# Row maxima turned and copied by ScalarE into the queries' operand, with the scores six steps behind the maxima

### Which function is being tuned?

```python
xn = _layernorm(x)                                     # x: (8, 512, 128)
q, k, v = proj(Wq, bq), proj(Wk, bk), proj(Wv, bv)     # 16 heads of width 8
attn = einsum('bhld,bhrd->bhlr', q, k) * scale
dist = clip(arange(L)[None, :] - arange(L)[:, None], -64, 8) + 64
rel = einsum('bhld,lrd->bhlr', q, dist_emb[dist]) * scale
out = softmax(attn + rel) @ v                          # then @ Wo.T + bo
s = xn @ Win + bin_                                    # 64 features
g = einsum('btmh,mh->btm', relu(s[..., None] * W1 + b1), W2) + b2
return x + attention + (g @ Wout + bout)
```

### What does the change do?

The maxima of a chunk are now stored by half of the heads and then by step, and the turn is eight matmuls of one column each, in place of two of four columns; they leave one row of 512 values per half at partitions 0 and 32 of a bank. ScalarE copies each of these two rows straight to its row of `qbd`, behind the exponential of the same step (the first chunk: ahead of the copy of the values). VectorE's copy and the transfers are gone. The maxima's row moves from row 48 to row 32 of each half, and the third part of the operand to row 33. The scores run six steps behind the maxima instead of seven, and the last chunk's turn is one step later, in step 32.

```diff
--- before.py
+++ after.py
@@ -51,7 +51,13 @@
 CB = CH // J
 PARTS = 4
 
-MROW = 3 * 2 * D
+MROW = 2 * 2 * D
+
+
+def part_row(g, a):
+
+    return 64 * g + 2 * D * a + (1 if 2 * D * a >= MROW else 0)
+
 
 
 RBEG = GQ + RIGHT
@@ -88,7 +94,7 @@
 Q_BANK, K_BANK = 0, 1
 B0 = 3
 O_BANK = 7
-AHEAD = 7
+AHEAD = 6
 VSTEP = AHEAD + LT + 1
 SUMS, TURN, OUT = range(3)
 
@@ -108,9 +114,7 @@
 
 def row_chunk(k):
 
-    if k == NPAIR - 1:
-        return NCH - 1
-    return k // GC - 1 if k % GC == 0 and GC <= k < NPAIR else None
+    return k // GC - 1 if k % GC == 0 and 0 < k <= NPAIR else None
 
 
 def ring_banks(k):
@@ -122,8 +126,8 @@
 
     order = [2, Q_BANK, O_BANK, K_BANK]
     user, plan = {}, {}
-    for k in range(NPAIR):
-        for who in [("max", 2 * k), ("max", 2 * k + 1)] + ([("row", row_chunk(k))] if row_chunk(k) is not None else []):
+    for k in range(NPAIR + 1):
+        for who in ([("max", 2 * k), ("max", 2 * k + 1)] if k < NPAIR else []) + ([("row", row_chunk(k))] if row_chunk(k) is not None else []):
             bank = next(b for b in order if b in ring_banks(k))
             plan[who] = bank, user.get(bank)
             user[bank] = who
@@ -204,8 +208,7 @@
         rden = sb("rden", [P, NH])
         onorm = sb("onorm", [P, NH, D])
         oT = sb("oT", [P, P])
-        mcol = sb("mcol", [P, NCH, 2, 2, GC // 2], F16)
-        mrow = sb("mrow", [GC, 2, 2 * P], F16)
+        mcol = sb("mcol", [P, NCH, 2, GC], F16)
         rows = sb("rows", [P, H])
         s_in = sb("s_in", [P, L // 2])
         relu = sb("relu", [P, INNER, L // 2])
@@ -234,10 +237,9 @@
         b_hi = sem("b_hi")
         a_full, a_free, b_full, e_done = sem("a_full"), sem("a_free"), sem("b_full"), sem("e_done")
         p_done, o_free, s_rec = sem("p_done"), sem("o_free"), sem("s_rec")
-        w_full, w_free, o_full, o_ev = sem("w_full"), sem("w_free"), sem("o_full"), sem("o_ev")
+        w_full, c_row, o_full, o_ev = sem("w_full"), sem("c_row"), sem("o_full"), sem("o_ev")
         c_idle = sem("c_idle")
         r_full, g_step, d_out = sem("r_full"), sem("g_step"), sem("d_out")
-        d_m = [sem("d_m0"), sem("d_m1")]
         NQDMA = 12
         NG = 10
 
@@ -255,12 +257,12 @@
 
             for g in range(2):
                 for r in range(2):
-                    row = 64 * g + 2 * D * a + D * r
+                    row = part_row(g, a) + D * r
                     eng.dma_start(qbd[row:row + D, :, r], q_d[x][g, :, r].rearrange("s d q -> d s q")).then_inc(d_qbd, 16)
 
         def load_keys(eng, a, x, k0, k1, landed):
             for g in range(2):
-                row = 64 * g + 2 * D * a
+                row = part_row(g, a)
                 eng.dma_start(kst[row:row + 2 * D, :, k0:k1], k_d[x][g, :, :, k0:k1].rearrange("s r k -> r s k")).then_inc(landed, 16)
 
         def spread_heads(op, c):
@@ -298,19 +300,12 @@
                 load_keys(sp, 1, 1, 0, TA, d_kst)
                 sp.wait_ge(d_q[1], 16)
                 load_diagonal(sp, 2, 1)
-                for c in range(NCH):
-                    if c == 1:
-
-                        sp.wait_ge(d_k2[0], 16)
-                        load_keys(sp, 0, 0, TA, TW, d_kst2)
-                        load_keys(sp, 2, 0, TA, TW, d_kst2)
-                        sp.wait_ge(d_k2[1], 16)
-                        load_keys(sp, 1, 1, TA, TW, d_kst2)
-                    sp.wait_ge(w_free, c + 1)
-                    for u in range(2):
-                        dst = bass.AP(qbd, MROW * 8 * L + CH * c + 2 * GQ * u, [[64 * 8 * L, 2], [L, HG], [1, 2 * GQ]])
-                        src = bass.AP(mrow, (u * 2 + c % 2) * 2 * P, [[2 * 4 * P, 2], [2 * GQ, HG], [1, 2 * GQ]])
-                        sp.dma_start(dst, src).then_inc(d_m[c % 2], 16)
+
+                sp.wait_ge(d_k2[0], 16)
+                load_keys(sp, 0, 0, TA, TW, d_kst2)
+                load_keys(sp, 2, 0, TA, TW, d_kst2)
+                sp.wait_ge(d_k2[1], 16)
+                load_keys(sp, 1, 1, TA, TW, d_kst2)
                 for n in range(LT):
                     sp.wait_ge(o_ev, 3 * max(n, 2) + 3)
                     sp.dma_start(out[n * P:(n + 1) * P], base[:, n]).then_inc(d_out, 16)
@@ -378,7 +373,10 @@
 
                     if before:
                         what, n = before
-                        pe.wait_ge(a_free if what == "max" else w_free, n + 1)
+                        if what == "max":
+                            pe.wait_ge(a_free, n + 1)
+                        else:
+                            pe.wait_ge(c_row, 2 * n + 2)
 
                 def max_order(p):
 
@@ -441,7 +439,7 @@
                         if i >= 2:
                             pe.wait_ge(e_done, i - 1)
                         if i % LT == 0:
-                            pe.wait_ge(d_m[c % 2], 16 * 2 * (c // 2 + 1))
+                            pe.wait_ge(c_row, 2 * (c + 1))
                             pe.wait_ge(c_bqp, 2 * (SPREAD.index(c) + 1))
                     if not near(i):
                         if turn:
@@ -499,9 +497,10 @@
                     bank, before = PLAN["row", c]
                     wait_bank(before)
                     pe.wait_ge(a_free, 2 * GC * (c + 1))
-                    for n in range(2):
-                        m = nc.tensor.matmul(ps[0:GC, bank, n * P:(n + 1) * P], mcol[:, c, n].rearrange("p s u -> p (s u)"), ident16[:],
-                                             start=(n == 0), stop=True, skip_group_check=True)
+                    for u in range(GC):
+                        for s in range(2):
+                            m = nc.tensor.matmul(ps[32 * s:32 * s + 1, bank, u * P:(u + 1) * P], mcol[:, c, s, u:u + 1], ident16[:],
+                                                 start=(u == 0), stop=True, skip_group_check=True, tile_position=(0, 32 * s))
                     m.then_inc(w_full, 1)
 
                 def event(what, i):
@@ -617,8 +616,8 @@
                     if k < NPAIR:
                         if i != 0:
                             max_rel(k)
-                        if row_chunk(k) is not None and k < NPAIR - 1:
-                            row(row_chunk(k))
+                    if row_chunk(k) is not None:
+                        row(row_chunk(k))
 
                     if 0 <= i < NEXP and near(i):
                         exp_rel(i)
@@ -626,8 +625,6 @@
                     j = i - (LT + 1)
                     if 0 <= j < NEXP and j % (2 * LT) < LT:
                         values(j // (2 * LT), j % (2 * LT))
-                    if k == NPAIR - 1:
-                        row(NCH - 1)
                     if k < 2:
 
                         if k == 0:
@@ -649,14 +646,6 @@
 
             @block.vector
             def _(dve):
-                def row(c):
-                    dve.wait_ge(w_full, c + 1)
-                    if c >= 2:
-                        dve.wait_ge(d_m[c % 2], 16 * 2 * (c // 2))
-                    src = ps[0:GC, PLAN["row", c][0], 0:2 * P]
-                    nc.vector.tensor_copy(mrow[:, c % 2].rearrange("m (h x j) -> m x h j", h=HG, j=J),
-                                          src.rearrange("m (x h j) -> m x h j", h=HG, j=J)).then_inc(w_free, 1)
-
                 def event(what, i):
                     dve.wait_ge(o_full, 3 * i + 1 + what)
                     to = event_bank(what, i)
@@ -734,10 +723,8 @@
                         for n, s in enumerate((1, 0)):
                             dve.wait_ge(a_full, 2 * k + n + 1)
                             u = k % GC
-                            nc.vector.tensor_reduce(mcol[:, k // GC, u % 2, s, u // 2:u // 2 + 1], ps[:, PLAN["max", 2 * k + n][0]], AX_X, ALU.max,
+                            nc.vector.tensor_reduce(mcol[:, k // GC, s, u:u + 1], ps[:, PLAN["max", 2 * k + n][0]], AX_X, ALU.max,
                                                     negate=True).then_inc(a_free, 1)
-                            if row_chunk(k) is not None and n == (k == NPAIR - 1):
-                                row(row_chunk(k))
                         if k == 0:
                             nc.vector.scalar_tensor_tensor(out=kl[:, TA:TW], in0=ps[:, K_BANK, P:L], scalar=col(COL_BK), in1=kh[:, KL + P:KW],
                                                            op0=ALU.add, op1=ALU.subtract).then_inc(c_kl, 1)
@@ -796,10 +783,21 @@
                     nc.scalar.activation(relu[:, k], s_in[:], ACT.Relu, bias=lw[:, L_B1 + k:L_B1 + k + 1],
                                          scale=lw[:, L_W1 + k:L_W1 + k + 1]).then_inc(r_full, 1)
 
+                def row(c):
+
+                    act.wait_ge(w_full, c + 1)
+                    if c == 0:
+                        act.wait_ge(c_qbd0, 1)
+                    for s in range(2):
+                        src = ps[32 * s:32 * s + 1, PLAN["row", c][0]].rearrange("m (x h j) -> m h x j", h=HG, j=J)
+                        dst = qbd[64 * s + MROW:64 * s + MROW + 1, :, :, CH * c:CH * (c + 1)].rearrange("m s r (x j) -> m (s r) x j", j=J)
```

(6 more changed lines are left out.)

### What does the profiler show before the change?

One profiled execution on the slowest core, in us unless ns is written; L12 is line 12 of the kernel. 1 busy time (PEld: TensorE's weight loads), 2 busy tenths in 40 slices (PEclk: granted clock), 3 DMA queues, 4 the chain that ended last, 5 costly groups with the idle time before them and its releaser, 6 DMA issues.

```text
span 88.2 us, 4151 instructions; the slowest of 8 cores (87.2 to 88.2 us)
## 1 busy us (share of the span) xinstructions
PE 73.8 (84%) x1671; PEld 48.5 (55%) x1671; DVE 57.0 (65%) x122; ACT 53.9 (61%) x74; POOL 50.6 (57%) x52
## 2 busy tenths in 40 slices
PE   2998978889679989998889999888989878898430
PEld 1333544444256875677667577656657656767310
DVE  3187579997999786868898668898756631200230
ACT  2317797399777578676667694484634667764200
POOL 6970244999999999999979829998000000000000
PEclk9999999999995799999999999999999999999998
DMA  0728014585230000000000000000000000110001
GB/s 0 212 41 255 14 59 110 161 199 177 50 86 8 0 0 8 0 7 0 8 4 7 1 7 0 12 0 0 7 1 7 0 8 0 51 46 0 0 0 30
DMA packets 4161, 3.48 MB, mean 39 GB/s; under 512 B 816, under 2 KB 4016, under 8 KB 4144
## 3 DMA queue, kind: packets, MB, share of 16 engines
q1 hardware_dynamic: 3104, 2.30, 9.7%
q10 hardware_dynamic: 1040, 0.93, 4.0%
HBM read 2.23 MB, written 0.98 MB: 36 GB/s over the span
## 4 chain that ended last, share of the span: by engine, by line
PE 51%; DVE 22%; issue 14%; ACT 5%; DMA 4%; DVEq 1%; ACTq 0%
PE ps L492 13%; DVE mcol L737 13%; PE ps L400 8%; PE ps L465 5%; PE ps L418 5%; PE ps L478 4%; DMA ew<-early 4%; PE ps L453 3%; ACT prob L829 2%; DVE mrow L657 2%; PE ps L536 2%; DVE oT L669 2%; PE ps L556 1%; PE ps L522 1%; PE ps L568 1%
## 5 line engine op out<-in xcount | busy, mean ns | idle before, releaser
L737 DVE TENSOR_REDUCE mcol<-ps 128x1 f16<-128x512 f32 x64 | 41.2, 686 | 9.5 <-PE ps L418 9.1
L829 ACT ACTIVATE prob<-ps 128x1024 f32<-128x1024 f32 x32 | 32.4, 1025 | 18.3 <-PE ps L478 11.4
L492 PE MATMUL ps<-prob,vrow 128*16 128x128 f32 x512 | 17.5, 273 | 0.8 <-ACT prob L829 0.5
L276 POOL TENSOR_TENSOR bq<-bqc,m4h 128x512 f16<-128x512 f16 x16 | 16.1, 1033 | 0.0
L400 PE MATMUL ps<-kh,bd 64*128 64x24 f16 (+32 forms) x126 | 13.1, 281 | 2.6 <-DVE mcol L737 2.3
L492 PEld LDWEIGHTS ps<-prob,vrow 128*16 128x16 f32 x512 | 12.5, 97 | 2.6 <-issue 1.6
L542 PE MATMUL ps<-idle 128*128 128x512 f16 x25 | 8.1, 475 | 1.6 <-DVE idle L677 1.6
L366 POOL TENSOR_TENSOR relu<-relu 128x1024 f32<-128x1024 f32 (+2 forms) x6 | 8.7, 1454 | 1.2 <-POOL relu L362 0.5
L796 ACT ACTIVATE relu<-s_in,lw 128x256 f32<-128x256 f32 x16 | 8.9, 592 | 0.0
L465 PE MATMUL ps<-qbd,kst 64*128 64x64 f16 x224 | 8.5, 195 | 0.3 <-PE ps L465 0.3
L269 POOL TENSOR_TENSOR bd<-qnh,m8h 128x512 f16<-128x512 f16 x7 | 7.2, 1034 | 2.1 <-DVE bd L269 2.1
(11 more groups left out here) (86 smaller groups left out, 71.0 us busy)
## 6 DMA issues: line engine op xcount, KB each, us to landing
lw<-late SPq DMA_DIRECT2D x1, 440.0 KB, 4.3
base<-x SPq DMA_DIRECT2D x2, 128.0 KB, 3.4
qbd<-q_heads_hi SPq DMA_DIRECT2D x8, 32.0 KB
kst<-keys_hi ACTq DMA_DIRECT2D x4, 64.0 KB, 2.4
qbd<-mrow SPq DMA_DIRECT2D x16, 1.0 KB
out<-base SPq DMA_DIRECT2D x4, 64.0 KB, 1.6
traw<-toep_raw SPq DMA_DIRECT2D x1, 224.0 KB, 3.0
ew<-early ACTq DMA_DIRECT2D x1, 203.5 KB, 3.3
```

Source lines behind the costliest of these rows:

```text
L276: return op(to[:, b0:b1], frm.unsqueeze(3).broadcast_to(shape), m4h[:].unsqueeze(1).unsqueeze(1).broadcast_to(shape), ALU.mult)
L492: m = nc.tensor.matmul(ps_o[32 * (h % 4):32 * (h % 4) + VW, h // 4 * P:(h // 4 + 1) * P], vrow[:, rt, h], prob[:, lt % 2, rt, :, h], start ...
L737: nc.vector.tensor_reduce(mcol[:, k // GC, u % 2, s, u // 2:u // 2 + 1], ps[:, PLAN["max", 2 * k + n][0]], AX_X, ALU.max, negate=True).the ...
L829: nc.scalar.activation(dst, src, ACT.Exp, scale=SCALE).then_inc(e_done, 1)
```

### What were the times without the change?

| what | before |
|---|---|
| time, median of 3 | 89.77 us (89.44 to 90.18) |
| the profiled execution | 89.86 us, span of its slowest core 88.2 us |
| spans of the 8 cores | 87.2 to 88.2 us |
| TensorE matmul busy | 73.8 us (84%) |
| VectorE busy | 57.0 us (65%) |
| ScalarE busy | 53.9 us (61%) |
| GpSimd busy | 50.6 us (57%) |
| chain that ended last | TensorE 51%, VectorE 22% (of the span, L737 13% and the copy L657 2%), ScalarE 5% |
| granted TensorE clock | full, but a mean of 0.66 from 25 to 30 us |

### Faster or slower?

New time over old: 1.0534, so slower.

| | before | changed |
|---|---|---|
| time, median | 89.70 us (89.44 to 90.18, 4 runs) | 94.72 us (94.23 to 96.12, 4 runs) |
| ratio | | 1.0534, 95% interval 1.0451 to 1.0617 |
| median of the eight cores' spans | 87.7 us | 92.1 us |

The change makes the kernel 5.3% slower. The execution of 96.12 us was a slow one, which the ratio leaves out and the median holds, so the medians lie further apart than the ratio says. It is the one that was profiled; its core 0 is behind the others at 94.5 us.

The account below looks back on a forecast made before the run. The prediction took TensorE, busy 84% of the span, to set the pace once the scores run. Its terms, -1.2 + 0.5 + 0.7 + 1.4 + 0.8 = +2.2 us, were halved to +1.1 us: 90.9 us, range 88.9 to 92.3.

Parts of the forecast that it names:

- elsewhere the exponential comes early enough: At units other than 12 and 20, the exponential was expected early enough for ScalarE's copies to add no wait.
- The cost of a copy: On ScalarE, one copy of 512 elements takes 0.585 us whatever it carries, so two take about 1.2 us per chunk.
- The waits ahead of units 12 and 20: Copies behind the exponentials of units 10 and 18 end late for units 12 and 20: 0.7 us each, 1.4 us.
- the lost step: At the start, the saved step, worth about 1.3 us, is lost because copies fill ScalarE's 1.10 us gap before the first exponential.
- the prediction's two terms for it: At the start: 0.5 us for maxima one step behind, 0.7 us for maxima work moved into the crowded steps.
- VectorE's copy as a gain of 1.2 us: Removing VectorE's copy, about 1.8 us of the chain, gives TensorE back 1.2 us of its 2.3 us waiting for VectorE.
- the longer turn as a loss of 0.8 us: The turn's eight matmuls in place of two add perhaps 0.1 us per chunk, 0.8 us.
- Taking half of the sum: Some of the +2.2 us total falls into waits that are there anyway, so half is taken: +1.1 us.

### Why was the prediction wrong?

The prediction gave 90.9 us, 88.9 to 92.3, with slower as the likeliest way. The direction was right and the size was not: 94.72 us, +5.0 us instead of +1.1 us (+4.8 us by the ratio of 1.0534).

**Main cause: the 1.2 us that ScalarE spends per chunk of 64 queries on two one-row copies, placed in its chain of exponentials.** A copy of 1x512 took 574 ns, sixteen of them 9.2 us. With each copy cut to 4 elements (151 ns, the other maxima left out, all else kept), the kernel took 91.46 us, 1.0147 of before, where the whole change was at 1.0534. With the scores seven steps behind besides, it took 90.37 us, 1.0017. So of the 5.3 points, 3.9 are the copies' length and 1.3 the distance of six steps. What remains, 0.2 points with an interval of 0.4 to either side, can't be told from nothing. These shares hold in this order only: with whole copies seven steps gained nothing (95.19 us, 1.0563), and there the copies' length was worth 5.5 points. At either distance it is the larger part by far.

The rows give the price of an element: (574 - 151) / (512 - 4) = 0.83 ns, with one partition in use. The Trainium skill, "ScalarE: Activation LUTs", section "What ACT_TABLE_LOAD costs", gives 0.833 ns per element and lane for an ACTIVATE, and the trace's slope agrees. In these traces a row on one partition is as dear as 128 of them: 574 ns against 585 ns for ScalarE's 128x512 copies.

**The step that failed: "elsewhere the exponential comes early enough".** A unit is 64 queries by 128 keys. The prediction let the copies cost 1.4 us ahead of units 12 and 20, whose operand they write, and nothing at the other units, because only the wait for the row itself was looked at and not the exponentials that queue behind the copies. Their length was worth 3.9 points, about 3.5 us. Two cores that began unit 0 at the same time show where, one with whole copies and one with 4-element copies. The whole copies put the exponentials 0.8 us behind at unit 12 and 0.7 us at unit 20, as foreseen, and another 0.5 us at unit 7 and 0.4 us at unit 15, which need no new row and only stand behind the copies. These four places are 2.4 of the 3.1 us by which the last exponential was late; 0.5 us lie ahead of unit 6, where the core with whole copies had a lower clock, and 0.3 us between units 7 and 10 were not traced. Making the copies ahead of the exponential at units 10 and 18 shows the queue too: the row came in time, and unit 12 still waited 0.58 us for an exponential. That kernel took 93.06 us.

**The cost of a copy: right.** The prediction took 0.585 us from a 128x512 copy and "whatever it carries"; 0.574 us was measured.

**The waits ahead of units 12 and 20: right mechanism, a little small.** The prediction counted 0.7 us each; TensorE waited 1.04 and 0.99 us. It came to these units 1.44 and 1.48 us after the start of the exponential two units ahead, as before the change (1.50 us). But the matmul began 0.25 us after the end of the copy that it waited for, and this step was not counted.

**The start: the lost step right, its cause not.** The prediction said that the step saved at the start is lost, as the copies fill ScalarE's queue. It is lost: the first exponential began at 24.96 us against 25.11 us. But with 4-element copies it still began at 24.91 us, with 0.55 us of idle time ahead of it, so the copies are not needed for this. TensorE waited 1.2 us for unit 0's operands there. The profile puts this wait on GpSimd's products on some cores and on the transfers of the queries' low halves on others. The two products that unit 0 needs were done 2.06 us after 20.34 us, at 22.4 us, so I read it as the transfers; that is an inference. At seven steps the maxima filled this time and the wait was 0.3 us. The two distances differ by 1.3 points when the copies are short, about 1.2 us, and the prediction's two terms for it came to 1.2 us; as one of them had another cause and whole copies show no such difference, the agreement is in part luck.

**VectorE's copy as a gain of 1.2 us, the longer turn as a loss of 0.8 us: no gain seen.** At seven steps with short copies, where VectorE's copy and the transfers are gone, the time is 1.0017 of before. TensorE's wait for the maxima went from 2.3 us to 1.6 us there; it fell to 0.2 us on the cores shown only at six steps. The longer turn (0.39 us for eight matmuls against 0.27 us for two, so up to 1.0 us over eight chunks) and 0.3 us of ScalarE per chunk stand against the gain; how they divide was not measured.

**Taking half of the sum: another 1.1 us.** The terms gave +2.2 us, and without the halving the forecast would have been 92.0 us, still 2.6 us below the +4.8 us. The halving rested on no row: before the change TensorE waited only 0.5 us for exponentials in all, so there were hardly any such waits for the new ones to fall into.

**A term that was missing: the clock, the smaller part.** Over 24 to 36 us the granted clock was below full on seven of the eight cores of the changed kernel (0.72 to 0.86 on average, so at the lower of its two levels, 1.2 instead of 2.4 GHz, for part of that time), on one of eight before, on one of eight with 4-element copies at six steps. TensorE had just idled at unit 0 and again at unit 2 (1.25 and 0.64 us on core 5), but core 2 with 4-element copies idled as long there (1.21 and 0.64 us) and kept the full clock, so these two waits alone don't tell when it falls. In the run with 4-element copies at six steps the one core at 0.72 had a span of 89.3 us, where the others lay at 86.8 to 88.6 us: an estimate of about 1 us for the lost clock, from a single core. The loss doesn't need it: with whole copies at seven steps five of the eight cores kept the full clock in this stretch, and their spans were 91.9 to 93.0 us against at most 88.2 us before. What is lost to the clock at six steps is part of the 3.9 points, not beside them; its exact share stays open.

The first theory after the result, that the distance of six steps was the cause, fell: with seven steps and whole copies the kernel took 95.19 us, ratio 1.0563. And six steps without ScalarE's copies, the transfers kept, took 99.37 us; the first units of the chunks then waited 4.2 us for the transfers on the slowest core.

### What carries over to other kernels?

A transfer hidden behind enough steps can cost next to nothing: before the change TensorE waited at most 0.3 us in all for these. Replacing it by copies puts their full length on an engine whose results are waited for within two steps. Price a narrow copy by its elements along the row and not by its partitions, then add it to every chain on that engine: not only to what reads the copy, but to everything queued behind it for the next two or three steps. That ScalarE was busy for only 61% of the span on average did not make room for another 1.2 us in one step. And a sum of such terms should not be halved without a row that shows where the overlap is.

### What did the runs show of the hardware?

One-row copies from PSUM took 574 ns on ScalarE and 684 ns on VectorE for 512 elements; ScalarE's with 4 elements took 151 ns. Two copies of one row in a run took 1.17 us on ScalarE, no less than twice one, while four relus of 592 ns took 2.07 us, 0.3 us less than four times one. A matmul that waited for such a copy began 0.25 us after its end (46.00 to 46.25 us, 62.00 to 62.25 us).
